# Exponentials moved from PSUM to SBUF in a softmax-pooling block on one NeuronCore, with DVE adding half of four chunks a sample, a later W2 and one more store queued

## The chip, the cores and the metric

The kernel runs on one core of one Trainium2 chip. The metric is device time in microseconds of the whole program: the median of several runs. Beside the plain runs there is one profiled execution, from which all rows come; its engines are PE (matmul; its weight loads stand apart as PEld), DVE (vector), ACT (scalar), POOL (GpSimd) and SP (which here only issues the large DMAs). SPq, ACTq and the like are the queues from which an engine issues.

## The reference

`x` has the shape (16, 256, 128, 128) in float32: 16 samples, 256 channels, 16384 positions. For each sample:

```python
xf = x.reshape(n, c, h * w)
logits = einsum('ncs,c->ns', xf, w1) + b1          # one logit a position
attn = softmax(logits, axis=-1)                     # over the 16384 positions
pooled = einsum('ncs,ns->nc', xf, attn)             # 256 numbers a sample
ctx = einsum('oc,nc->no', w2, pooled) + b2
out = x + ctx[:, :, None, None]
```

Every element of `x` is needed twice, for the pooling and for the sum at the end, and the sum needs a context that depends on the whole sample. A sample is 16.8 MB. It is read once and written once, so 268 MB go in and 268 MB go out.

## The kernel before, in words

The 256 channels lie on 128 partitions as two halves. `xs` is a ring of 13 slots in SBUF; a slot takes a group of 2048 positions of both halves (2 MB). A sample has 8 groups and 16 chunks of 1024 positions. `x` is added to in place in its slot, and the slot is stored from there.

For each chunk, PE multiplies the slot by `neg_w1`, a 128x128 tile per half in which every column holds the same negated weights (line 198), so that each partition of `logits` in PSUM (3 buffers of 1024) gets the same negated logits. DVE then adds the bias and takes the chunk's minimum in one pass over PSUM (line 284, `chunk_min`). ACT takes the exponential against that minimum, in place in PSUM, with the sum as accumulator (line 237, `chunk_exp`). DVE multiplies each half of the chunk by the exponentials and accumulates the product (line 293, `chunk_pool`: two passes, one operand in SBUF and one in PSUM). PE may write a logits buffer again when the chunk three before it is pooled (`chunk_pooled`).

DVE's order is the minimum of chunk k, then the pooling of chunk k-1, and so on. At the end of a sample `finish_pool` joins the 16 partial results with the weights that ACT makes (line 243), PE multiplies the pooled vector by `w2T` (`map_pooled`, line 208), and DVE makes the `context` (line 320). After that the sample's 16 chunks get their context added: half 0 by ACT (line 249, `add_context`; four chunks at once, the others one behind each exponential of the next sample), half 1 by POOL (line 174, all 16 chunks in order).

SP issues every large DMA from one list. It first issues the loads of 13 groups. The 13th waits until W2, which was loaded into that slot's place, has been transposed by PE (after chunk 5 of sample 0). Then for each group j SP waits until both halves are added, issues the store of j, waits until the store of j-1 has landed (line 160), and issues the load that goes into that slot. The four small loads (`w1`, `b1`, `w2`, `b2`) are issued by ACT at the start.

Of the kernel before, what the change touches and what calls it, by code (L numbers as in the profile page):

```python
# [5 lines left out]
def context_block_kernel(nc: bass.Bass, x: bass.AP, w1: bass.AP, b1: bass.AP, w2: bass.AP, b2: bass.AP,  # L6
# [18 lines left out]
    ROUND = 3  # L25
    LEAD = 4
    WARM_UPS = 12
    DONE = 16
    LAST = SAMPLES - 1
    W2_AT = 5  # L30
# [21 lines left out]
    with ExitStack() as ctx:  # L52
# [17 lines left out]
        neg_top = sb("neg_top", [P, ROUND])  # L70
        weights = sb("weights", [P, ROUND, CHUNKS])
        weighted = sb("weighted", [P, HALVES + 1, CHUNKS])
        total = sb("total", [P, ROUND])
        inverse = sb("inverse", [P, ROUND])
# [5 lines left out]

# [11 lines left out]
        w1_spread = sem("w1_spread")  # L92
        w1_ones = sem("w1_ones")
# [18 lines left out]
        first_half_added = sem("first_half_added")  # L112
        second_half_added = sem("second_half_added")
# [9 lines left out]
        def _(sp):  # L123
# [14 lines left out]

            def store(j):
                n, g = divmod(j, GROUPS)  # L140
                s = j % SLOTS
                if store_in_pieces(j):
                    for k in range(PER):
                        sp.wait_ge(first_half_added, j * PER + k + 1)
                        sp.wait_ge(second_half_added, j * PER + k + 1)
                        sp.dma_start(out_v[:, n, :, g * GROUP + k * CHUNK:g * GROUP + (k + 1) * CHUNK],
                                     xs[:, s, :, k * CHUNK:(k + 1) * CHUNK]).then_inc(slot_stored[s], DONE)
                else:
                    sp.wait_ge(first_half_added, (j + 1) * PER)
                    sp.wait_ge(second_half_added, (j + 1) * PER)  # L150
# [15 lines left out]
        def _(pool):  # L166
# [11 lines left out]
        def _(pe):  # L178
# [7 lines left out]
            def chunk_logits(n, k):  # L186
# [29 lines left out]
            pe.wait_ge(w1_spread, HALVES)  # L216
# [10 lines left out]
        def _(act):  # L227
            with nc.allow_non_contiguous_dma(reason="256 weights, 256 biases and 128 times a bias"):
                act.dma_start(w1_cols[:, :], w1.rearrange("(h p) -> p h", p=P)).then_inc(w1_loaded, DONE)
                act.dma_start(neg_b1[:, :], b1.to_broadcast([P, 1])).then_inc(b1_loaded, DONE)  # L230
                act.dma_start(w2_rows, w2.rearrange("(h p) c -> p h c", p=P)).then_inc(w2_loaded, DONE)
                act.dma_start(b2_cols[:, :], b2.rearrange("(h p) -> p h", p=P)).then_inc(b2_loaded, DONE)
# [127 lines left out]
```

## Time and profile before

| | |
|---|---|
| median of 3 runs | 1307.54 us (1305.98 to 1313.22) |
| profiled execution, its own time | 1314.7 us |
| its span, first to last instruction | 1312.8 us |
| PE / DVE / ACT / POOL busy | 77% / 71% / 44% / 55% |
| moved by DMA | 537.66 MB, 410 GB/s over the span |
| share of the main DMA queue | 98.6% of 16 engines' span |

The busy shares are averages over the start (sample 0 has no sums to add), the long middle and the end (the last sample has no next one beside it). The profiled execution lies 7.2 us above the median of the runs; its own time is 1.9 us above its span.

### The profile page before, as it was taken

To read this page: it belongs to the slowest core of one execution; us is meant where nothing else is said; L and a number is where in the kernel's file an instruction comes from. 1 tells how busy PE (TensorE), PEld (TensorE's weight loads), DVE (VectorE), ACT (ScalarE), POOL (GpSimd) and SP (SyncE) were. 2 spreads that over 40 slices of the span, in tenths; PEclk is the share of its full clock that TensorE was granted. 3 is DMA by queue.
4 is the path that set the end of the run, shared out by engine and by line. 5 is a ranking of instruction groups with operands and counts; after the bars stand their busy time and mean duration, and the time that the engine had idled before them with its cause. 6 is when DMAs were issued, how large, how long until landed. Compare 5 with 4: busy or idle time off the path is not lost.

```text
span 1312.8 us, 8033 instructions
## 1 busy us (share of the span) xinstructions
PE 1015.9 (77%) x2204; PEld 433.9 (33%) x2204; DVE 926.7 (71%) x1685; ACT 580.2 (44%) x785; POOL 723.4 (55%) x262
## 2 busy tenths in 40 slices
PE   9979797879778688777878778788777887778810
PEld 4333333324333333333323333333333333333310
DVE  6979696776767677666786767767667776677630
ACT  2355454435444454543535444354443544444450
POOL 0066573909458192763908548092670926719257
PEclk9989898998989899888998989899888998889865
DMA  9969999999999999999999999999999999999978
GB/s 360 420 238 401 427 424 416 427 420 427 426 427 429 425 428 426 428 427 427 428 426 426 426 422 427 426 424 420 395 410 405 417 418 405 419 400 417 411 295 364
DMA packets 76348, 537.66 MB, mean 410 GB/s; under 512 B 5136, under 2 KB 5392, under 8 KB 15888
## 3 DMA queue, kind: packets, MB, share of 16 engines
q1 hardware_dynamic: 75344, 536.89, 98.6%
q10 hardware_dynamic: 960, 0.26, 0.1%
q8 instruction: 18, 0.29, 0.1%
q14 instruction: 26, 0.21, 0.0%
HBM read 268.70 MB, written 268.44 MB: 409 GB/s over the span
## 4 chain that ended last, share of the span: by engine, by line
DMA 71%; PE 11%; DVE 7%; POOL 5%; issue 3%; SPq 2%; ACT 1%; POOLq 0%; DVEq 0%
DMA out_dram<-xs 65%; PE logits L198 10%; DMA xs<-in_x_dram 6%; DVE products L293 5%; POOL xs L174 5%; DVE logits L284 1%; PE mapped L208 1%; SPq L134 1%; SPq L136 0%; ACT xs L249 0%; ACT logits L237 0%; SPq L131 0%; POOLq L52 0%; DVE weighted L308 0%; DVE context L320 0%
## 5 line engine op out<-in xcount | busy, mean ns | idle before, releaser
L198 PE MATMUL logits<-xs,neg_w 128*128 128x512 f32 x2048 | 983.0, 635 | 133.4 <-DMA xs<-in_x_dram 126.2
L174 POOL TENSOR_SCALAR xs<-xs,context 128x1024 f32<-128x1024 f32 x256 | 722.7, 2844 | 581.7 <-DVE context L320 581.7
L198 PEld LDWEIGHTS logits<-xs,neg_w 128*128 128x128 f32 x2048 | 401.7, 203 | 702.0 <-issue 476.3
L293 DVE SCALAR_TENSOR_TENSOR products<-xs,logits 128x1024 f32<-128x1024 f32 x512 | 603.8, 1217 | 0.6
L237 ACT ACTIVATE logits<-logits,neg_max 128x1024 f32<-128x1024 f32 x256 | 278.6, 1088 | 594.7 <-DVE logits L284 594.7
L284 DVE TENSOR_SCALAR_CACHE_REDUCE logits<-logits,neg_b 128x1024 f32<-128x1024 f32 x256 | 330.5, 1291 | 294.7 <-PE logits L198 293.7
L249 ACT ACTIVATE xs<-xs,context 128x1024 f32<-128x1024 f32 x256 | 285.3, 1136 | 99.2 <-DVE context L320 99.2
L208 PE MATMUL mapped<-pooled,w2T 128*128 128x1 f32 x128 | 29.4, 351 | 109.5 <-DVE weighted L308 109.5
L208 PEld LDWEIGHTS mapped<-pooled,w2T 128*128 128x128 f32 x128 | 28.5, 328 | 122.3 <-issue 122.3
L237 ACT ACTIVATION_READ_ACCUMULATOR logits<-logits,neg_max 128x1 f32 x256 | 49.3, 193 | 0.0
L293 DVE DVE_READ_ACCUMULATOR products<-xs,logits 128x1 f32 x512 | 42.3, 83 | 0.0
L284 DVE DVE_READ_ACCUMULATOR logits<-logits,neg_b 128x1 f32 x256 | 36.3, 142 | 0.0
L320 DVE SCALAR_TENSOR_TENSOR context<-mapped,inverse,b_cols 128x2 f32<-128x2 f32 x16 | 3.5, 220 | 28.6 <-PE mapped L208 28.6
L215 PE MATMUL mapped<-xs 128*128 128x128 f32 x24 | 5.5, 428 | 1.5 <-POOL xs L169 1.5
L215 PEld LDWEIGHTS mapped<-xs 128*128 128x128 f32 x24 | 5.2, 331 | 1.5 <-POOL xs L169 1.5
L308 DVE SCALAR_TENSOR_TENSOR weighted<-pools,weights 128x16 f32<-128x16 f32 x32 | 4.4, 173 | 1.7
L243 ACT ACTIVATE weights<-neg_max,neg_top 128x16 f32<-128x16 f32 x16 | 4.7, 295 | 0.0
L270 DVE TENSOR_SCALAR neg_w<-neg_w,w_cols 128x128 f32<-128x128 f32 x2 | 0.5, 284 | 4.1 <-DMA w_cols<-in_L_conv_w_dram 4.1
L316 DVE RECIPROCAL inverse<-total 128x1 f32<-128x1 f32 x16 | 2.6, 164 | 0.7 <-DVE weighted L312 0.2
L300 DVE TENSOR_REDUCE neg_top<-neg_max 128x1 f32<-128x16 f32 x16 | 2.7, 170 | 0.5
L308 DVE DVE_READ_ACCUMULATOR weighted<-pools,weights 128x1 f32 x32 | 2.6, 82 | 0.2 <-issue 0.2
L312 DVE SCALAR_TENSOR_TENSOR weighted<-sums,weights 128x16 f32<-128x16 f32 x16 | 2.7, 170 | 0.0
(13 smaller groups left out, 5.7 us busy)
## 6 DMA issues: line engine op xcount, KB each, us to landing
out_dram<-xs SPq DMA_DIRECT2D x126, 2048.0 KB, 19.1
xs<-in_x_dram SPq DMA_DIRECT2D x110, 2048.0 KB, 14.7
xs<-in_x_dram SPq DMA_DIRECT2D x35, 1024.0 KB, 14.1
out_dram<-xs SPq DMA_DIRECT2D x4, 1024.0 KB, 4.0
xs<-in_x_dram SPq DMA_DIRECT2D x2, 512.0 KB, 4.8
xs<-in_L_conv_w_dram ACTq DMA_DIRECT2D x1, 256.0 KB, 10.2
w_cols<-in_L_conv_w_dram ACTq DMA_DIRECT2D x1, 1.0 KB, 4.4
neg_b<-in_L_conv_b_dram ACTq DMA_DIRECT2D x1, 0.5 KB, 6.5
```

The costliest lines, as they stand in the source:

```text
L134: sp.dma_start(xs[:, s], x_v[:, n, :, g * GROUP:(g + 1) * GROUP]).then_inc(slot_loaded[s], DONE)
L174: nc.gpsimd.tensor_scalar(resident(n, k, 1), resident(n, k, 1), context[:, n % ROUND, 1:2], None, ALU.add).then_inc(second_half_added, 1)
L198: last = nc.tensor.matmul(logits[:, c % LOGIT_BUFS, b * BANK:(b + 1) * BANK], neg_w1[:, h, :], resident(n, k, h, b * BANK, (b + 1) * BANK) ...
L208: last = nc.tensor.matmul(mapped[:, oh:oh + 1], w2T[:, ch, oh * P:(oh + 1) * P], pooled[:, n % ROUND, ch:ch + 1], start=(ch == 0), stop=(c ...
L215: nc.tensor.matmul(mapped[:, 0:P], identity, identity, start=True, stop=True)
L237: nc.scalar.activation(logits[:, c % LOGIT_BUFS, :], logits[:, c % LOGIT_BUFS, :], ACT.Exp, bias=neg_max[:, n % ROUND, k:k + 1], scale=-1. ...
L243: nc.scalar.activation(weights[:, n % ROUND, :], neg_max[:, n % ROUND, :], ACT.Exp, bias=neg_top[:, n % ROUND:n % ROUND + 1], scale=-1.0). ...
L249: nc.scalar.activation(resident(n, k, 0), resident(n, k, 0), ACT.Identity, bias=context[:, n % ROUND, 0:1], scale=1.0).then_inc(first_half ...
L284: nc.vector.tensor_scalar(y, y, neg_b1[:, 0:1], None, ALU.add, ALU.min, accum_out=neg_max[:, n % ROUND, k:k + 1]).then_inc(min_ready, 1)
L293: last = nc.vector.scalar_tensor_tensor(out=products[:, h, :], in0=resident(n, k, h), scalar=1.0, in1=logits[:, c % LOGIT_BUFS, :], op0=AL ...
L308: last = nc.vector.scalar_tensor_tensor(out=weighted[:, h, :], in0=pools[:, r, h, :], scalar=1.0, in1=weights[:, r, :], op0=ALU.mult, op1= ...
L320: nc.vector.scalar_tensor_tensor(out=context[:, r, :], in0=mapped[:, 0:HALVES], scalar=inverse[:, r:r + 1], in1=b2_cols[:, :], op0=ALU.mul ...
```

## The change

The change does five things. (1) ACT writes the exponentials to `exps`, two buffers in SBUF, and PE waits for ACT's exponential (`exp_ready`) before it writes a logits buffer again. The product passes of DVE read both operands from SBUF; the first writes its product to `products`, the second over the exponentials. ACT gets a wait on `chunk_pooled` for its buffer. (2) DVE adds half 1 of a sample's first four chunks (`add_urgent`, right behind the context); POOL adds the other twelve. SP waits on one or the other semaphore. (3) The loads of `w2` and `b2` are issued by ACT behind its first exponential, and PE transposes W2 after chunk 10. (4) `neg_w1` is one column a half, read by PE as a stationary operand that is broadcast to 128 columns, and the memset and the two spreading passes on DVE are replaced by one tiny pass. (5) SP waits, after the store of j, for that of j-2, and issues the load for that slot. Scratch tiles are packed more tightly and the small per-sample tiles have 2 rounds in place of 3.

```diff
-    ROUND = 3
+    EXP_BUFS = 2
+    ROUND = 2
     LEAD = 4
+    QUEUED = 2
+    URGENT = 4
-    W2_AT = 5
+    W2_AT = 10
...
-        products = sb("products", [P, HALVES, CHUNK])
-        w1_cols = sb("w1_cols", [P, HALVES])
-        neg_w1 = sb("neg_w1", [P, HALVES, P])
+        exps = sb("exps", [P, EXP_BUFS, CHUNK])
+        products = sb("products", [P, CHUNK])
+        neg_w1 = sb("neg_w1", [P, HALVES])
...
+            def wait_added(n, k):
+                sp.wait_ge(first_half_added, n * CHUNKS + k + 1)
+                if k < URGENT:
+                    sp.wait_ge(urgent_half_added, n * URGENT + k + 1)
+                else:
+                    sp.wait_ge(second_half_added, n * (CHUNKS - URGENT) + k - URGENT + 1)
...
             for j in range(TOTAL):
                 store(j)
-                if j > 0 and j - 1 + SLOTS < TOTAL:
-                    sp.wait_ge(slot_stored[(j - 1) % SLOTS], stores_signalled(j - 1))
-                    load(j - 1 + SLOTS)
+                if QUEUED <= j < TOTAL - SLOTS + QUEUED:
+                    sp.wait_ge(slot_stored[(j - QUEUED) % SLOTS], stores_signalled(j - QUEUED))
+                    load(j - QUEUED + SLOTS)
...
                 pool.wait_ge(context_ready, n + 1)
-                for k in range(CHUNKS):
+                for k in range(URGENT, CHUNKS):
...
                 if c >= LOGIT_BUFS:
-                    pe.wait_ge(chunk_pooled, c + 1 - LOGIT_BUFS)
+                    pe.wait_ge(exp_ready, c + 1 - LOGIT_BUFS)
...
-                        last = nc.tensor.matmul(logits[:, c % LOGIT_BUFS, b * BANK:(b + 1) * BANK], neg_w1[:, h, :],
+                        last = nc.tensor.matmul(logits[:, c % LOGIT_BUFS, b * BANK:(b + 1) * BANK],
+                                                neg_w1[:, h:h + 1].to_broadcast([P, P]),
...
-                nc.scalar.activation(logits[:, c % LOGIT_BUFS, :], logits[:, c % LOGIT_BUFS, :], ACT.Exp,
+                if c >= EXP_BUFS:
+                    act.wait_ge(chunk_pooled, c + 1 - EXP_BUFS)
+                nc.scalar.activation(exps[:, c % EXP_BUFS, :], logits[:, c % LOGIT_BUFS, :], ACT.Exp,
...
                     chunk_exp(n, k)
+                    if n == 0 and k == 0:
+                        act.dma_start(w2_rows, w2.rearrange("(h p) c -> p h c", p=P)).then_inc(w2_loaded, DONE)
...
-            nc.vector.memset(neg_w1[:, :, :], -1.0).then_inc(w1_ones, 1)
...
+            nc.vector.tensor_scalar(neg_w1[:, :], neg_w1[:, :], -1.0, None, ALU.mult).then_inc(w1_negated, 1)
...
-                for h in range(HALVES):
-                    last = nc.vector.scalar_tensor_tensor(out=products[:, h, :], in0=resident(n, k, h), scalar=1.0,
-                                                          in1=logits[:, c % LOGIT_BUFS, :], op0=ALU.mult,
-                                                          op1=ALU.mult, accum_out=pools[:, n % ROUND, h, k:k + 1])
+                for h, scratch in enumerate((products[:, :], exps[:, c % EXP_BUFS, :])):
+                    last = nc.vector.scalar_tensor_tensor(out=scratch, in0=resident(n, k, h), scalar=1.0,
+                                                          in1=exps[:, c % EXP_BUFS, :], op0=ALU.mult, op1=ALU.mult,
+                                                          accum_out=pools[:, n % ROUND, h, k:k + 1])
...
+            def add_urgent(n):
+                dve.wait_ge(context_ready, n + 1)
+                for k in range(URGENT):
+                    nc.vector.tensor_scalar(resident(n, k, 1), resident(n, k, 1), context[:, n % ROUND, 1:2], None,
+                                            ALU.add).then_inc(urgent_half_added, 1)
...
                 finish_pool(n)
+                add_urgent(n)
```

## Rows read from the trace of the kernel before

**Rows 1.** The page: DMA's rate in 40 slices of the span.

```profile
GB/s 360 420 238 401 427 424 416 427 420 427 426 427 429 425 428 426 428 427 427 428 426 426 426 422 427 426 424 420 395 410 405 417 418 405 419 400 417 411 295 364
```

**Rows 2.** Windows from context to context: busy time of each engine, granted clock, DMA.

```profile
core 0: us, PE busy (x) PEld busy (x) DVE busy (x) ACT busy (x) POOL busy (x), PEclk, DMA share, GB/s
0.00:75.70 75.70, 65.50 (x165) 30.73 (x166) 59.25 (x109) 20.77 (x34) 0.69 (x6) 0.97 0.90 364
...
298.20:923.10 624.90, 502.22 (x1080) 212.64 (x1080) 456.84 (x825) 288.12 (x390) 361.37 (x128) 0.92 1.01 426
923.10:1260.50 337.40, 259.96 (x552) 111.47 (x552) 236.40 (x437) 146.09 (x199) 180.69 (x64) 0.89 1.00 407
1260.50:1312.80 52.30, 0.00 (x0) 0.00 (x0) 0.12 (x1) 16.72 (x16) 45.16 (x16) 0.50 0.78 323
```

**Rows 3.** Windows around the first context, same columns.

```profile
72.00:74.00 2.00, 0.22 (x2) 0.25 (x2) 1.79 (x11) 0.00 (x0) 0.00 (x0) 0.50 0.00 0
85.00:90.00 5.00, 4.76 (x11) 1.82 (x10) 5.00 (x11) 3.22 (x4) 5.00 (x2) 1.00 0.43 171
```

**Rows 4.** Waits of SP's queue: in total, times, longest.

```profile
SPq L134 <- DMA out_dram<-xs: 870.8, 99, 10.7
...
SPq L145 <- POOL xs L174: 66.1, 4, 37.5
```

**Rows 5.** Groups of instructions: busy us, mean ns of one, idle before.

```profile
L198 PE MATMUL logits<-xs,neg_w 128*128 128x512 f32 x2048 | 983.0, 635 | 133.4 <-DMA xs<-in_x_dram 126.2 <-DVE products L293 5.8
L174 POOL TENSOR_SCALAR xs<-xs,context 128x1024 f32<-128x1024 f32 x256 | 722.7, 2844 | 581.7 <-DVE context L320 581.7
...
L249 ACT ACTIVATE xs<-xs,context 128x1024 f32<-128x1024 f32 x256 | 285.3, 1136 | 99.2 <-DVE context L320 99.2
```

**Rows 6.** The product passes (groups) while POOL rests, 20 to 65 us.

```profile
L293 DVE SCALAR_TENSOR_TENSOR products<-xs,logits 128x1024 f32<-128x1024 f32 x25 | 29.5, 1217 | 0.0
```

**Rows 7.** The same group while POOL adds, 76 to 121 us.

```profile
L293 DVE SCALAR_TENSOR_TENSOR products<-xs,logits 128x1024 f32<-128x1024 f32 x20 | 23.6, 1217 | 0.0
```

**Rows 8.** DVE's timeline behind the first context, up to its first product passes.

```profile
75.72 0.22 DVE L320 SCALAR_TENSOR_TENSOR context<-mapped,inverse,b_cols 128x2 f32<-128x2 f32 x1 [1.80 <-PE mapped L208]
80.72 1.29 DVE L284 TENSOR_SCALAR_CACHE_REDUCE logits<-logits,neg_b 128x1024 f32<-128x1024 f32 x1 [4.78 <-PE logits L198]
...
84.15 1.29 DVE L284 TENSOR_SCALAR_CACHE_REDUCE logits<-logits,neg_b 128x1024 f32<-128x1024 f32 x1 [2.08 <-PE logits L198]
...
85.36 1.22 DVE L293 SCALAR_TENSOR_TENSOR products<-xs,logits 128x1024 f32<-128x1024 f32 x1
...
86.50 1.22 DVE L293 SCALAR_TENSOR_TENSOR products<-xs,logits 128x1024 f32<-128x1024 f32 x1
```

**Rows 9.** POOL's timeline, last sample: its 16 adds in one row.

```profile
1260.72 45.16 POOL L174 TENSOR_SCALAR xs<-xs,context 128x1024 f32<-128x1024 f32 x16 [37.77 <-DVE context L320]
```

**Rows 10.** The chain that ended last: one chunk of PE; the end of a sample.

```profile
102.52 3.70 PE logits L198 x8
...
1255.57 2.38 DVE products L293 x4
1258.46 1.85 PE mapped L208 x8
```

**Rows 11.** SP's timeline: last first loads, first stores, last stores.

```profile
23.18 18.22 SPq L134 DMA_DIRECT2D xs<-in_x_dram  x5
78.98 3.19 SPq L146 DMA_DIRECT2D out_dram<-xs  x2
...
1230.73 8.99 SPq L151 DMA_DIRECT2D out_dram<-xs  x4
1263.63 3.19 SPq L146 DMA_DIRECT2D out_dram<-xs  x2
1272.10 34.23 SPq L151 DMA_DIRECT2D out_dram<-xs  x7
```

More of the change, by code:

```diff
@@ L69, in context_block_kernel @@
         pools = sb("pools", [P, ROUND, HALVES, CHUNKS])
-        neg_top = sb("neg_top", [P, ROUND])
+        smalls = sb("smalls", [P, 3, ROUND])
+        neg_top, total, inverse = (smalls[:, i, :] for i in range(3))
         weights = sb("weights", [P, ROUND, CHUNKS])
-        weighted = sb("weighted", [P, HALVES + 1, CHUNKS])
-        total = sb("total", [P, ROUND])
-        inverse = sb("inverse", [P, ROUND])
         pooled = sb("pooled", [P, ROUND, HALVES])
@@ L91, in context_block_kernel @@
         identity_made = sem("identity_made")
-        w1_spread = sem("w1_spread")
-        w1_ones = sem("w1_ones")
+        w1_negated = sem("w1_negated")
         b1_negated = sem("b1_negated")
@@ L112, in context_block_kernel @@
         first_half_added = sem("first_half_added")
+        urgent_half_added = sem("urgent_half_added")
         second_half_added = sem("second_half_added")
@@ L143, in store @@
                     for k in range(PER):
-                        sp.wait_ge(first_half_added, j * PER + k + 1)
-                        sp.wait_ge(second_half_added, j * PER + k + 1)
+                        wait_added(n, g * PER + k)
                         sp.dma_start(out_v[:, n, :, g * GROUP + k * CHUNK:g * GROUP + (k + 1) * CHUNK],
@@ L148, in store @@
                 else:
-                    sp.wait_ge(first_half_added, (j + 1) * PER)
-                    sp.wait_ge(second_half_added, (j + 1) * PER)
+                    wait_added(n, g * PER + PER - 1)
                     sp.dma_start(out_v[:, n, :, g * GROUP:(g + 1) * GROUP], xs[:, s]).then_inc(slot_stored[s], DONE)
@@ L215, in _ @@
                 nc.tensor.matmul(mapped[:, 0:P], identity, identity, start=True, stop=True)
-            pe.wait_ge(w1_spread, HALVES)
+            pe.wait_ge(w1_negated, 1)
             for n in range(SAMPLES):
@@ L228, in _ @@
             with nc.allow_non_contiguous_dma(reason="256 weights, 256 biases and 128 times a bias"):
[L229 removed]
+                act.dma_start(neg_w1[:, :], w1.rearrange("(h p) -> p h", p=P)).then_inc(w1_loaded, DONE)
                 act.dma_start(neg_b1[:, :], b1.to_broadcast([P, 1])).then_inc(b1_loaded, DONE)
[L231 to L232 removed]
             def chunk_exp(n, k):
@@ L257, in _ @@
                     chunk_exp(n, k)
+                    if n == 0 and k == 0:
+                        act.dma_start(w2_rows, w2.rearrange("(h p) c -> p h c", p=P)).then_inc(w2_loaded, DONE)
+                        with nc.allow_non_contiguous_dma(reason="256 biases"):
+                            act.dma_start(b2_cols[:, :], b2.rearrange("(h p) -> p h", p=P)).then_inc(b2_loaded, DONE)
                     if n > 0 and k + LEAD < CHUNKS:
@@ L307, in finish_pool @@
                 for h in range(HALVES):
-                    last = nc.vector.scalar_tensor_tensor(out=weighted[:, h, :], in0=pools[:, r, h, :], scalar=1.0,
+                    last = nc.vector.scalar_tensor_tensor(out=products[:, h * CHUNKS:(h + 1) * CHUNKS], in0=pools[:, r, h, :], scalar=1.0,
                                                           in1=weights[:, r, :], op0=ALU.mult, op1=ALU.mult,
@@ L311, in finish_pool @@
                 last.then_inc(pooled_ready, 1)
-                nc.vector.scalar_tensor_tensor(out=weighted[:, HALVES, :], in0=sums[:, r, :], scalar=1.0,
+                nc.vector.scalar_tensor_tensor(out=products[:, HALVES * CHUNKS:(HALVES + 1) * CHUNKS], in0=sums[:, r, :], scalar=1.0,
                                                in1=weights[:, r, :], op0=ALU.mult, op1=ALU.mult,
```

4 lines of the change are left out of this document (removed).

## The prediction, made before the changed kernel was run

> **What bounds the kernel now.** I read the windows from context to context first. From 298.2 to 923.1 us the DMA share is 1.01 and the rate 426 GB/s [rows 2]; POOL makes 128 adds there, 16 a sample, so these are 8 samples of 78.1 us each. The next 64 adds are 4 samples of 84.4 us at 407 GB/s, with the DMA share still 1.00. No engine comes near its limit in the middle: DVE is busy 456.8 of 624.9 us, PE 502.2. The reader is to see that the middle is set by transfers and that each engine has about a quarter of its time free there.
>
> The places where DMA rests are the start and the end. The rate in 40 slices falls to 238 GB/s in the third and to 295 in the last but one [rows 1]. Around the first context DMA does nothing from 72 to 74 us, and its share is 0.43 from 85 to 90 us [rows 3]: the 13 slots are full and no sum is ready. From the last context to the end, 52.3 us, the share is 0.78 [rows 2]. SP's queue mostly waits for stores of its own (870.8 us, which costs nothing while DMA is full), but four times it waits for POOL, 66.1 us in all, the longest 37.5 us [rows 4].
>
> The second thing to read is how much one engine does for a chunk. DVE starts a minimum at 84.15 us, the first product pass at 85.36 and the second at 86.50 [rows 8], so a chunk costs it 1.21 + 1.14 + 1.14 = 3.49 us. PE needs 3.70 us a chunk [rows 10]. POOL's 16 adds take 45.16 us, 2.82 us each [rows 9]. DMA gives 78.1 / 16 = 4.88 us a chunk. So DVE has 1.4 us a chunk to spare, and what uses that up makes it the bound.
>
> **The change part by part.**
>
> *Exponentials in SBUF.* The number of passes stays. ACT now writes SBUF; its nearest row is the add, 1136 ns with both sides in SBUF [rows 5], and 16 of them hide behind DVE. ACT's new wait on a pooled chunk is met beforehand: DVE's minimum of chunk k, for which ACT waits anyway, stands behind the pooling of k-2 in DVE's order. PE may refill a logits buffer one exponential after the minimum, about 2.3 us sooner; its waits on DVE's products are 5.8 us in the whole span [rows 5], about 0.4 us a sample, and hidden in the middle.
>
> The unknown is the product pass itself. In every row of before it has one operand in SBUF and one in PSUM, and it takes 1217 ns while POOL rests and 1217 ns while POOL adds [rows 6, 7]. After the change both operands are streams from SBUF, beside POOL's adds, which also read SBUF. No large DVE instruction of the trace has that form, so the price has two ends.
>
> Lower end: the pass stays at its step of 1.14 us beside POOL, as in rows 6 and 7, and DVE's 16 chunks fit into 78.1 us as before. Cost nothing. A gain below 1217 ns would be worth nothing in the middle either, where DMA ends last.
>
> Upper end: a pass and an add of POOL exclude each other. POOL's adds are twelve now, 12 x 2.82 = 33.8 us a sample. DVE's first pass comes 9.42 us after the context (85.36 against 75.72 + 0.22) [rows 8]. By then POOL has begun its fourth add, which ends 11.4 us after the context; eight are left. If pass and add take turns, a chunk costs 2 x (2.82 + 1.14) = 7.92 us, with the minimum hidden behind POOL, and uses up two adds: four chunks, 31.7 us. The other twelve run at PE's 3.70 us: 44.4 us. Joining the sample takes 2.8 us (from the end of the passes, 1255.57 + 2.38, to POOL's start at 1260.72) [rows 9, 10]. The period is 11.4 + 31.7 + 44.4 + 2.8 = 90.3 us. If DVE's two passes stay together and POOL gets in only during the minimum, a chunk costs 2.82 + 2.28 = 5.10 us and uses up one add: 11.4 + 8 x 5.10 + 8 x 3.70 + 2.8 = 84.6 us. Both are above 78.1, so compute would set the end in all 15 later samples. What is late next then: ACT's adds stand behind exponentials that wait for pooled chunks, and SP's stores behind those adds, but the slots they free are wanted only five groups later.
>
> Which end? The rows that are nearest differ in just the operand that moves, so they don't decide. I take the upper end as somewhat likelier: the pass needs two elements a step from the memory in which POOL is working, where it needed one. That is a judgment. The Trainium skill (SBUF — State Buffer, Who interferes with whom) says that a DVE instruction with two SBUF inputs and a GpSimd instruction that reads SBUF don't run together, and that the second waits for the whole of the first. By that rule the period is the 84.6 to 90.3 us above, and by rows 6 and 7 carried over it is 78.1; no run here yet shows such a pair.
>
> *DVE adds half 1 of four chunks.* No row has this pass. DVE's minimum does as many elements in 1.21 us and ACT's add takes 1136 ns [rows 5, 8]; I take 1.2 us, so 4.8 us a sample. Behind them on DVE stands the next sample's first minimum, which in before idles 4.78 us for PE's logits [rows 8]. That idle time is the cover; without it the cost is 4.8 us a sample, still inside DVE's spare time. Below, a pass of half that time changes nothing. POOL gets through a sample in 33.8 in place of 45.2 us.
>
> At the start the first store was issued at 78.98 us [rows 11], 3.04 us after the context; with ACT's 1.14 and DVE's 1.2 us it can go at 1.5: -1.5 us. The second group waited for POOL's fourth add; now it is ready 4.9 us after the context, and the 0.43 share of 85 to 90 us (2.9 us of rest) [rows 3] shrinks, though group 2 waits for ACT's add behind the exponential of chunk 1 at about 87.8 us: -2 us.
>
> At the end the last seven stores are paced by POOL: 34.23 us from the first issue to the last [rows 11]. With POOL done at 33.9 us, the eight stores of 2.1 MB are paced by DMA: 16.8 MB at 407 to 426 GB/s [rows 2] is 39.4 to 41.2 us, say 40.3. With 1.5 us to the first issue and 2.0 for a store beside its bytes (in before the last issue ends at 1306.3 [rows 11], and the span 6.5 us later, 4.9 of them for 2.1 MB; 0.4 for the issue itself), the tail is 43.8 in place of 52.3 us: -8.5.
>
> *W2 later.* 262 kB leave the first loads: at 420 GB/s 0.6 us. With PE's 0.4 us above, the first context comes 1.0 us sooner, at 74.9. SP now waits for the transposes of chunk 10, at about 49 us, to issue the 13th load; in before it was issued by 41.4 us (23.18 + 18.22) [rows 11]. The transfers already queued last until about 65 us (12 of 13 loads, all ended by 72 [rows 3]), so the wait is covered by some 15 us; without that cover it costs 5 us once.
>
> *w1 as a broadcast operand.* Three small DVE passes of less than 0.3 us each become one, ahead of a first load that is later anyway: nothing. The weight loads may read a broadcast column at another speed; PE's 635 ns a matmul overlap them [rows 5], and up to twice their time I count nothing.
>
> *Deeper queue.* In the middle DMA is already full (share 1.01), so it gives nothing. At the end it costs: the last load is issued behind one more store, 2.1 MB or 4.9 us at 426 GB/s. In before four stores were left when the last loads had gone (1230.73 us) [rows 11]; now three cover the last sample's computing.
>
> **The sum.** With exclusion, against the profiled execution: 74.9 to the first context, 15 periods of 87.4 us (the middle between 84.6 and 90.3, since nothing decides who goes first), 43.8 for the tail, 1.9 around the span: 74.9 + 1311 + 43.8 + 1.9 = 1432 us. Its ends are 1390 and 1475. The profiled execution lies 7.2 us over the median because of its 407 GB/s stretch; when compute sets the period that stretch is hidden, so I take nothing off.
>
> **The rivals.**
>
> *Passes and adds don't disturb each other.* Then the middle stays with DMA, and -1.0 - 1.5 - 2.0 - 8.5 + 4.9 = -8.1 us. Taken off the median, since this case keeps DMA's rates: 1299 us. Without the queue's 4.9 us it is 1294; with half of the tail's gain 1304. For it: rows 6 and 7. Against it: they hold no second SBUF operand. It decides from a pass that stays under 1.14 + 0.5 us beside POOL (the spare 1.4 us a chunk, less the adds): then it ends on the faster side.
>
> *POOL keeps its place for all its adds.* The passes wait 33.9 us, and the sample takes 33.9 + 16 x 3.70 + 2.8 = 95.9 us: 74.9 + 1439 + 43.8 + 1.9 = 1560 us. For it: POOL's adds follow without a gap (16 in 45.16 us) [rows 9].
>
> *DVE becomes the bound by its own work.* 16 x 3.49 + 4.8 + 2.8 = 63.4 us a sample, under 78.1: no time of its own, it is the first rival.
>
> **How the numbers follow.** Exclusion with turns of any kind 0.53 (1390 to 1475 is its own range), POOL keeping its place 0.05, no disturbance 0.42. A measurement tells about 0.5% from no change, 1301 to 1314 us. Of the 0.42, 0.30 lie below 1301 and 0.12 inside. So faster 0.30, same 0.12, slower 0.58. The predicted time is that of exclusion, 1432 us. The range has to reach the undisturbed case: 1296 to 1476 leaves out 1560 and its like (0.05), some of the turns above 1476 (0.03), and the undisturbed runs below 1296 (0.08).
>
> **What would show it.** Right: product passes that start late or last 2 us and more while POOL adds and 1.14 us once it is done, the DMA share in the middle falling to about 0.9, periods of 84 to 91 us. Wrong: product passes of 1.2 us beside POOL and periods of 78 us; then the gain must be seen in the tail, 44 in place of 52 us, and in the gap at 72 us. The tail's step is wrong if the last stores are still 5.6 us apart, the queue's if DMA has no rest before the last context, and W2's if DMA rests ahead of 65 us.

## The result and the profile after

The median went from 1308.82 us (4 runs, on the same chip) to 1292.49 us (4 runs, 1291.2 to 1292.81): ratio 0.9883, interval 0.9849 to 0.9918, so 1.2% faster. The prediction said 1432 us, range 1296 to 1476. The time lies below the range, on the side of the rival in which passes and adds don't disturb each other (1299 us).

The windows of the kernel after, at about the same places (columns as in [rows 2]):

```profile
0.00:73.00 73.00, 63.65 (x165) 31.97 (x166) 58.24 (x108) 20.75 (x34) 0.68 (x6) 0.95 0.94 377
...
295.40:928.20 632.80, 500.78 (x1086) 217.34 (x1085) 500.57 (x872) 289.43 (x392) 324.94 (x96) 0.91 1.01 426
928.20:1247.60 319.40, 255.70 (x548) 111.92 (x547) 250.76 (x437) 144.70 (x196) 162.84 (x48) 0.89 0.98 413
1247.60:1291.00 43.40, 0.00 (x0) 0.00 (x0) 4.39 (x5) 16.73 (x16) 35.20 (x12) 0.50 0.94 387
```

The middle holds 96 adds of POOL, which are now 8 samples, at 426 GB/s and share 1.01. Its bounds count adds: POOL rests at the end of each sample, so a bound can lie ahead of the context that it stands for. Here 928.2 us does so by 0.8 us; in [rows 2] 923.1 us does so by 7.3. The contexts themselves, before and after:

```profile
930.37 0.22 DVE L320 SCALAR_TENSOR_TENSOR context<-mapped,inverse,b_cols 128x2 f32<-128x2 f32 x1 [1.79 <-PE mapped L208]
...
928.96 0.22 DVE L326 SCALAR_TENSOR_TENSOR context<-mapped,smalls,b_cols 128x2 f32<-128x2 f32 x1 [1.80 <-PE mapped L214]
```

From context to context the 8 samples take 79.0 us each before (298.3 to 930.4) and 79.2 us after (295.2 to 929.0), at the same rate, so DMA still sets them. The time came from the other stretches. The first context starts at 72.8 us, 2.9 us earlier than in [rows 8], the four samples before the last context take 318.4 us where they took 330.0, and the tail is 43.4 us where it was 52.3 [rows 2]. The profiled execution before lies 7.2 us above its median, so not all of these 11.6 us need be the change's.

DMA's rate in 40 slices, and the engines' shares of the chain that ended last:

```profile
GB/s 360 419 328 402 426 425 421 426 421 427 424 427 427 427 426 427 428 422 425 427 426 428 426 427 428 426 427 427 428 426 426 427 426 424 416 425 425 425 277 405
...
DMA 52%; DVE 23%; PE 10%; issue 7%; POOL 6%; ACT 1%; SPq 0%; POOLq 0%; DVEq 0%
```

Against [rows 1] the third slice has risen from 238 to 328, and the slices from the 29th to the 38th, which lay at 395 to 419, are at 416 to 428. The last but one has fallen from 295 to 277. From 85 to 90 us, where DMA's share was 0.43 [rows 3], it is 0.92:

```profile
85.00:90.00 5.00, 5.00 (x13) 2.26 (x12) 5.00 (x9) 2.55 (x4) 5.00 (x2) 1.00 0.92 374
```

The groups that the prediction turned on:

```profile
L179 POOL TENSOR_SCALAR xs<-xs,context 128x1024 f32<-128x1024 f32 x192 | 646.2, 3383 | 635.3 <-DVE context L326 635.3
...
L299 DVE SCALAR_TENSOR_TENSOR products<-xs,exps 128x1024 f32<-128x1024 f32 x256 | 318.3, 1243 | 0.6
```

and the adds by tile (shortest / median / longest in ns, first and last start):

```profile
L179 POOL TENSOR_SCALAR xs<-xs,context x192: 2837/3514/4882, 73.1 to 1280.1; 128x1024 f32<-128x1024 f32 x192
L333 DVE TENSOR_SCALAR xs<-xs,context x64: 740/1134/1609, 73.0 to 1250.5; 128x1024 f32<-128x1024 f32 x64
```

The first product pass takes 1243 ns in the mean, where it took 1217 [rows 6, 7]; 13 of the 512 passes are longer than 1.3 us, the longest 2.1. POOL's add is the one that grew: from 2844 ns [rows 5] to a median of 3514. So something is shared, and POOL is the one that pays. It has 79 us a sample for about 41 us of adds, and little waits for it: in all, SP waited for POOL 36.8 us.

### The profile page after: what moved, and what is told of

Read it like the earlier page. It is cut to its first block, busy times and chain, and to the rows that moved or that the text cites. A ratio compares the mean times of both kernels' runs of the same rounds, so it can differ in the third digit from the quotient of the medians.

```text
span 1291.0 us, 8284 instructions
## 1 busy us (share of the span) xinstructions
PE 1005.1 (78%) x2204; PEld 443.3 (34%) x2204; DVE 999.8 (77%) x1747; ACT 580.1 (45%) x785; POOL 646.8 (50%) x198
## 4 chain that ended last, share of the span: by engine, by line
DMA 52%; DVE 23%; PE 10%; issue 7%; POOL 6%; ACT 1%; SPq 0%; POOLq 0%; DVEq 0%
DMA xs<-in_x_dram 26%; DMA out_dram<-xs 25%; PE logits L203 8%; DVE products L299 8%; DVE exps L299 6%; DVE logits L290 6%; POOL xs L179 6%; DVE xs L333 3%; PE mapped L214 2%; DVE products L314 0%; POOLq L55 0%; ACT exps L243 0%; ACT xs L255 0%; DVE context L326 0%; SPq L134 0%
## 5 line engine op out<-in xcount | busy, mean ns | idle before, releaser
L203 PE MATMUL logits<-xs,neg_w 128*128 128x512 f32 x2048 | 972.2, 635 | 127.5 <-DMA xs<-in_x_dram 127.5
L179 POOL TENSOR_SCALAR xs<-xs,context 128x1024 f32<-128x1024 f32 x192 | 646.2, 3383 | 635.3 <-DVE context L326 635.3
L203 PEld LDWEIGHTS logits<-xs,neg_w 128*128 128x128 f32 x2048 | 411.0, 204 | 675.9 <-issue 490.5
L243 ACT ACTIVATE exps<-logits,neg_max 128x1024 f32<-128x1024 f32 x256 | 285.0, 1113 | 583.3 <-DVE logits L290 583.3
L299 DVE SCALAR_TENSOR_TENSOR products<-xs,exps 128x1024 f32<-128x1024 f32 x256 | 318.3, 1243 | 0.6
L299 DVE SCALAR_TENSOR_TENSOR exps<-xs,exps 128x1024 f32<-128x1024 f32 x256 | 313.7, 1226 | 0.0
L333 DVE TENSOR_SCALAR xs<-xs,context 128x1024 f32<-128x1024 f32 x64 | 70.0, 1154 | 0.6
L243 ACT ACTIVATION_READ_ACCUMULATOR exps<-logits,neg_max 128x1 f32 x256 | 49.3, 193 | 0.0
L299 DVE DVE_READ_ACCUMULATOR products<-xs,exps 128x1 f32 x256 | 20.7, 81 | 0.0
L299 DVE DVE_READ_ACCUMULATOR exps<-xs,exps 128x1 f32 x256 | 20.6, 81 | 0.0
```

The source lines that it names most:

```text
L179: nc.gpsimd.tensor_scalar(resident(n, k, 1), resident(n, k, 1), context[:, n % ROUND, 1:2], None, ALU.add).then_inc(second_half_added, 1)
L243: nc.scalar.activation(exps[:, c % EXP_BUFS, :], logits[:, c % LOGIT_BUFS, :], ACT.Exp, bias=neg_max[:, n % ROUND, k:k + 1], scale=-1.0, a ...
L299: last = nc.vector.scalar_tensor_tensor(out=scratch, in0=resident(n, k, h), scalar=1.0, in1=exps[:, c % EXP_BUFS, :], op0=ALU.mult, op1=AL ...
L333: nc.vector.tensor_scalar(resident(n, k, 1), resident(n, k, 1), context[:, n % ROUND, 1:2], None, ALU.add).then_inc(urgent_half_added, 1)
```

## The experiments

Each kernel ran beside the kernel before on the same chip; ratios are to it, with a 95% interval. The kernel before had medians of 1305.19 to 1308.53 us in these comparisons, so runs of different comparisons are better compared by their ratios than by their medians. The first question was which part carries the gain, the second why the passes did not stall.

**1. Exponentials back in PSUM.** The kernel after, but ACT writes PSUM again, DVE multiplies by the exponentials there, and PE waits for the pooled chunk as before.

```diff
-                nc.scalar.activation(exps[:, c % EXP_BUFS, :], logits[:, c % LOGIT_BUFS, :], ACT.Exp,
+                nc.scalar.activation(logits[:, c % LOGIT_BUFS, :], logits[:, c % LOGIT_BUFS, :], ACT.Exp,
-                    pe.wait_ge(exp_ready, c + 1 - LOGIT_BUFS)
+                    pe.wait_ge(chunk_pooled, c + 1 - LOGIT_BUFS)
```

> The changed kernel with the exponentials back in PSUM, PE waiting for the pooled chunk again; all else as changed. Theory: the SBUF operand of the product passes slows POOL alone (3383 ns an add), never DVE, and the end is set by DMA; so POOL's adds go back to 2.84 us, and the time stays within 3 us of the changed kernel's 1292.5 (the first context comes 1 to 2 us later, near 75). Rival: the sooner release of PSUM carries much of the gain; then the time is 1298 or more.

Measured 1294.02 us, ratio 0.9905 (0.9883 to 0.9927). POOL's add has its old length again; by tile:

```profile
L179 POOL TENSOR_SCALAR xs<-xs,context x192: 2836/2842/3772, 75.1 to 1281.3; 128x1024 f32<-128x1024 f32 x192
```

The second stream from SBUF costs POOL 0.67 us an add. The end is 1.5 us later without it, with overlapping intervals: nothing that can be told from zero.

**2. No adds on DVE.** The kernel after with `URGENT = 0`: POOL adds all 16 chunks.

```diff
-    URGENT = 4
+    URGENT = 0
```

> The changed kernel with POOL adding half 1 of all 16 chunks again, none on DVE; all else as changed. Theory: DVE's adds carry most of the gain, in the tail (43.4 back to 52 us) and at the first stores (2 to 4 us): 1302 to 1305. Rival: the gain is in the middle (426 GB/s to the end) and the tail's part is lost again to the later last context: 1295 or less.

Measured 1310.47 us, ratio 1.0034 (1.0017 to 1.0051). SP's waits and DMA's rate:

```profile
SPq L141 <- POOL xs L176: 583.8, 90, 29.6
...
GB/s 360 420 247 387 427 425 416 425 425 427 426 427 428 426 427 426 427 427 426 428 426 426 426 428 425 427 407 426 419 412 415 408 426 407 415 412 383 411 283 364
```

Without DVE's four adds the change loses some 18 us and is slower than before. SP waits for POOL 90 times, the third slice falls to 247, and late slices of 383 to 419 are there again, as in [rows 1].

**3. The adds on DVE alone.** The kernel before with nothing but DVE's four adds a sample.

```diff
+    URGENT = 4
-                for k in range(CHUNKS):
+                for k in range(URGENT, CHUNKS):
...
+                add_urgent(n)
```

> The kernel before with DVE adding half 1 of four chunks a sample, and nothing else of the change. Theory: this part carries the change: tail 43.5 in place of 52.3 us, first stores sooner, and the last context not delayed by a deeper queue, so 1290 to 1295. Rival: the deeper queue or the early release of PSUM is needed for half of it: 1298 or more.

Measured 1291.86 us, ratio 0.9905 (0.9882 to 0.9929): 13.3 us faster by the medians, and the interval overlaps that of the whole change. The last context comes at 1243.4 us of a span of 1289.1, so the tail is 45.7 us, 6.6 less than in [rows 2]; the third slice holds 294 GB/s in place of 238, which in slices of 32 us is 1.7 MB or 3.9 us at 426 GB/s. That leaves some 3 us to the late slices.

**4. Eight adds on DVE.** The kernel after with `QUEUED = 1` and `URGENT = 8`.

```diff
-    QUEUED = 2
-    URGENT = 4
+    QUEUED = 1
+    URGENT = 8
```

> The changed kernel with one store queued and DVE adding half 1 of eight chunks in place of four. Theory: with four, only the first two groups and the tail's pace were late, and both are mended (the tail is paced by DMA), so more adds on DVE bring nothing: 1289 to 1292. Rival: POOL's pace at the head of each sample still holds back stores: 1284 to 1287. Other rival: eight adds delay the next sample's first minimum and with it the last contexts: 1293 or more.

Measured 1291.85 us, ratio 0.9888 (0.9858 to 0.9919). Run 7 is the same with four adds on DVE (ratio 0.9871, 0.9845 to 0.9898). Four more adds bring nothing: with four, the tail is already set by the eight stores.

**5. Exponentials in SBUF alone.** The kernel after with `URGENT = 0`, `QUEUED = 1` and W2 at the start; what is left of the change is the place of the exponentials, the sooner release of the logits buffer and `w1` as one column.

```diff
-    QUEUED = 2
-    URGENT = 4
+    QUEUED = 1
+    URGENT = 0
-    W2_AT = 10
+    W2_AT = 5
```

> The kernel before with the exponentials in SBUF, w1 broadcast and the tighter tiles, but POOL adding all 16 chunks, W2 early and one store queued. Theory: the passes slow POOL's adds (3.3 us and more, 16 in about 53 us in place of 45), and stores at the head of a sample wait for POOL, so it is slower than before by 1 to 5 us. Rival: the sooner release of PSUM brings the first context 2 us forward and that stays: 2 us faster than before.

Measured 1299.64 us, ratio 0.9962 (0.9932 to 0.9992): about 6 us faster by the medians and 5 by the ratio, against my theory, which had it slower. POOL's 16 adds now take 51 to 55 us of a sample, but for the last, and the first context comes at 73.1 us.

**6. The same with the late release.** As 5, but PE waits for the pooled chunk before it writes a logits buffer again.

```diff
-                    pe.wait_ge(exp_ready, c + 1 - LOGIT_BUFS)
+                    pe.wait_ge(chunk_pooled, c + 1 - LOGIT_BUFS)
```

> The run with the exponentials in SBUF alone, but PE waits for the pooled chunk again before it writes a logits buffer. Theory: the 6 us of that run come from PE, which no longer waits for DVE's two passes while samples 0 and 1 are bound by computing (contexts at 73.4 and 139.6 in place of 76.0 and 144.8); so the contexts go back to 75 and 144 and the time to 1304 to 1311. Rival: the gain lies in w1 as a broadcast operand or in the passes: 1299 to 1301 again.

Measured 1305.38 us, ratio 0.9984 (0.9958 to 1.0011). By the medians the 6 us of run 5 are gone. By the ratios 2.9 us are, and the intervals overlap, so the time alone doesn't show what the release is worth. The traces show where it acts. The chain that ended last, within the first sample, of this kernel (start, us, what):

```profile
18.49 3.69 PE logits L200 x8
...
23.55 1.09 DVE products L294 x2
24.64 1.16 DVE exps L294 x2
25.84 3.70 PE logits L200 x8
```

and the same with the sooner release, run 5:

```profile
14.62 13.77 PE logits L200 x32
...
39.98 1.26 DVE logits L285 x2
41.24 1.09 DVE products L294 x2
42.33 0.31 DVE exps L294
...
43.48 1.26 DVE logits L285 x2
```

With the late release PE's chunk and DVE's pooling take turns: 7.35 us from one chunk of PE to the next but one, 3.67 a chunk. With the sooner release PE makes four chunks in 13.77 us, 3.44 each, and then DVE sets the pace, 3.50 us from minimum to minimum. Sixteen chunks gain 16 x 0.17 = 2.7 us: the first context comes at 73.1 us instead of 75.8, the second sample's first add at 139.64 instead of 145.13.

**7. Queue of one.** The kernel after with `QUEUED = 1`.

```diff
-    QUEUED = 2
+    QUEUED = 1
```

> The changed kernel with SP waiting for the store before (j-1) as in the kernel before; all else as changed. Theory 1: the deeper queue only delays the last loads, and DMA's 11 us of rest before the last context shrinks by 4.9: 1288. Theory 2: the deeper queue is what keeps the rate at 426 GB/s after 920 us, where the kernel before had 395 to 423; then the rate falls again there and the time is 1296 to 1305.

Measured 1290.28 us (1285.11 to 1292.87), ratio 0.9871 (0.9845 to 0.9898). That is 2.2 us under the kernel after by the medians, and inside its interval.

**8. Queue of two alone.** The kernel before with SP waiting for the store of j-2.

```diff
-                if j > 0 and j - 1 + SLOTS < TOTAL:
-                    sp.wait_ge(slot_stored[(j - 1) % SLOTS], stores_signalled(j - 1))
-                    load(j - 1 + SLOTS)
+                if 2 <= j < TOTAL - SLOTS + 2:
+                    sp.wait_ge(slot_stored[(j - 2) % SLOTS], stores_signalled(j - 2))
+                    load(j - 2 + SLOTS)
```

> The kernel before with two stores queued and nothing else. Theory: the last context moves back by one store and POOL paces the tail as before: 4 to 5 us slower than before. Rival: a deeper queue keeps DMA's rate even after 920 us and wins back more than that: 3 to 8 us faster than before.

Measured 1312.4 us, ratio 1.0048 (1.0022 to 1.0075): 6.8 us slower.

**9. Two stores queued, but one at the end.** The kernel after, where SP lags two stores behind until group 103 and one store for the last loads (`lagged` gives the number of loads due).

```diff
-                if QUEUED <= j < TOTAL - SLOTS + QUEUED:
-                    sp.wait_ge(slot_stored[(j - QUEUED) % SLOTS], stores_signalled(j - QUEUED))
-                    load(j - QUEUED + SLOTS)
+                for i in range(lagged(j - 1), lagged(j)):
+                    sp.wait_ge(slot_stored[i % SLOTS], stores_signalled(i))
+                    load(i + SLOTS)
```

> The changed kernel with two stores queued up to group 103 and one from there on. Theory: the last load goes out one store sooner, DMA's rest before the last context shrinks from 11 us to about 6, and the rest of the span keeps the changed kernel's even rate: 1287 to 1288, narrower than the run with one store throughout (1285 to 1293). Rival: the last context is set by computing and not by the last load: 1292.

Measured 1289.85 us (1288.88 to 1293.87), ratio 0.9891 (0.987 to 0.9911). Windows just before the last context, of the kernel after:

```profile
1235.00:1240.00 5.00, 3.45 (x9) 1.19 (x7) 5.00 (x10) 1.21 (x2) 0.00 (x0) 1.00 0.62 262
1240.00:1245.00 5.00, 0.00 (x0) 0.00 (x0) 4.86 (x10) 1.40 (x3) 0.00 (x0) 0.82 0.09 38
1245.00:1250.00 5.00, 1.83 (x8) 1.78 (x8) 3.10 (x11) 2.35 (x3) 2.29 (x1) 0.50 0.10 38
```

and of this one, whose last context comes at 1243.5 us:

```profile
1240.00:1245.00 5.00, 1.84 (x8) 1.78 (x8) 3.03 (x12) 1.24 (x2) 1.18 (x1) 0.50 0.26 108
```

In the kernel after DMA rests for 0.38 x 5 + 0.91 x 5 + 0.90 x 5 = 11 us while DVE finishes the last sample; the single lag at the end leaves some 4 us of rest. Of these 7 us 2.6 arrive in the median and none in the ratio (0.9883 for the kernel after): nothing that can be told from zero.

**10. The last load ahead of its store.** As 9, and from group 114 on SP has no lag, so the last loads are issued before the next store.

```diff
+    LAST_LOADS = 114
```

> As the run that goes to one store at group 104, and for the last load no store at all is queued ahead: SP waits for the store whose slot it takes and issues the load before the next store. Theory: another store (4.9 us) is left to cover the last sample's computing, against about 2 us in which DMA has nothing queued: 1284 to 1286. Rival: the empty queue costs as much as it brings: 1288 or more.

Measured 1290.87 us, ratio 0.9893 (0.9874 to 0.9912). DMA's share is 1.01 from 1220 us up to the last context, but two late slices fall to 387 and 362 GB/s. In the second of them lies a rest that the kernel after doesn't have there:

```profile
1210.00:1220.00 10.00, 6.33 (x15) 2.67 (x14) 7.89 (x14) 5.34 (x7) 0.00 (x0) 0.97 0.76 227
```

So part of what the rest before the last context gave back, the emptier queue took; the slice of 387 has share 0.99 and stays unexplained.

**11. W2 early.** The kernel after with W2 and its bias among the first loads and `W2_AT = 5`.

```diff
-    W2_AT = 10
+    W2_AT = 5
```

> The changed kernel with W2 loaded at the start and transposed after chunk 5, as before; all else as changed. Theory: 262 kB are back in the first loads, the first context is 0.6 us later, nothing else moves: 1293. Rival: the first loads are slowed by more than their bytes, because the small loads stand between them: first context 2 us later and 1294 to 1295.

Measured 1292.51 us, ratio 0.9896 (0.987 to 0.9921): no difference. The first context comes at 73.5 instead of 72.8 us.

**12. POOL behind DVE's adds.** The kernel after, where POOL starts when DVE's four adds are done.

```diff
                 pool.wait_ge(context_ready, n + 1)
+                pool.wait_ge(urgent_half_added, (n + 1) * URGENT)
```

> The changed kernel with POOL starting its twelve adds only when DVE has done its four. Theory: DVE's add next to POOL is slowed, as POOL's is (the shortest took 740 ns, the median 1134); without POOL all four take 0.75 us or less, 3 us together in place of 4.4, and the last sample's twelve adds on POOL take 33.9 in place of 35.2 us. Rival: 1.13 us is the pass's own time at one element a clock, and only the first of a row is short: 4.4 us again. The time stays at 1292.5 either way.

One run, 1292.81 us. The adds by tile:

```profile
L334 DVE TENSOR_SCALAR xs<-xs,context x64: 746/748/754, 72.7 to 1249.0; 128x1024 f32<-128x1024 f32 x64
```

An add of DVE alone takes 748 ns. Beside POOL its adds alternate; the timeline of the kernel after at the first context:

```profile
73.05 0.75 DVE L333 TENSOR_SCALAR xs<-xs,context 128x1024 f32<-128x1024 f32 x1
73.72 1.61 DVE L333 TENSOR_SCALAR xs<-xs,context 128x1024 f32<-128x1024 f32 x1
```

So an add of POOL keeps an add of DVE off for 1.61 - 0.75 = 0.86 us, of the 2.84 us that it takes.

**13. Which operand.** The kernel after, but DVE multiplies by the logits in PSUM while ACT still writes the exponentials to SBUF, so the pooled vector is made without the exponentials. PE waits for the pooled chunk again, since the logits are read longer.

```diff
-                    pe.wait_ge(exp_ready, c + 1 - LOGIT_BUFS)
+                    pe.wait_ge(chunk_pooled, c + 1 - LOGIT_BUFS)
...
-                                                          in1=exps[:, c % EXP_BUFS, :], op0=ALU.mult, op1=ALU.mult,
+                                                          in1=logits[:, c % LOGIT_BUFS, :], op0=ALU.mult, op1=ALU.mult,
```

> The changed kernel where ACT still writes the exponentials to SBUF, but DVE's passes multiply with the logits in PSUM; the pooled vector is thus made without the exponentials. Theory: POOL is slowed by DVE's second stream from SBUF and not by ACT's writes, so its adds go back to a median of 2842 ns. Rival: ACT's 128x1024 writes to SBUF slow POOL: still 3500 ns.

One run, 1296.99 us. POOL's adds by tile:

```profile
L179 POOL TENSOR_SCALAR xs<-xs,context x192: 2834/2841/3773, 75.2 to 1284.3; 128x1024 f32<-128x1024 f32 x192
```

They are as short as in run 1. ACT's writes to SBUF don't lengthen them; DVE's second stream from SBUF does.

**14. Adds of 2048.** The kernel after, but POOL adds a whole group at once: the same elements in 6 instructions a sample.

```diff
-                for k in range(URGENT, CHUNKS):
-                    nc.gpsimd.tensor_scalar(resident(n, k, 1), resident(n, k, 1), context[:, n % ROUND, 1:2], None,
-                                            ALU.add).then_inc(second_half_added, 1)
+                for g in range(URGENT // PER, GROUPS):
+                    half = xs[:, (n * GROUPS + g) % SLOTS, 1, :]
+                    nc.gpsimd.tensor_scalar(half, half, context[:, n % ROUND, 1:2], None,
+                                            ALU.add).then_inc(second_half_added, PER)
```

> The changed kernel with POOL adding a whole group of 2048 elements in one instruction, 6 in place of 12 a sample. Theory: an add of POOL keeps a DVE pass with two SBUF streams off for only about 0.85 us of its 2.84 (DVE's second add of a sample takes 1.61 in place of 0.75 us), and by waiting falls into DVE's minimum (1.21 us) where it meets no pass; with 2048 elements the hold is 1.7 us, longer than the minimum, so passes of about 1.7 us and more appear beside POOL, some one a POOL instruction, where there were 13 long ones in all. The time stays at 1292.5 plus or minus 2. Rival: passes simply go first and never wait: still 1219 ns throughout. Other rival: the whole instruction keeps the pass off: passes of up to 5 us.

Measured 1375.92 us, ratio 1.0523 (1.0477 to 1.0568). Groups, then DVE's timeline in one sample:

```profile
L300 DVE SCALAR_TENSOR_TENSOR products<-xs,exps 128x1024 f32<-128x1024 f32 x256 | 392.9, 1535 | 2.6
L300 DVE SCALAR_TENSOR_TENSOR exps<-xs,exps 128x1024 f32<-128x1024 f32 x256 | 311.2, 1216 | 0.0
```

```profile
488.07 18.29 DVE L334 TENSOR_SCALAR xs<-xs,context 128x1024 f32<-128x1024 f32 x4
...
513.28 3.52 DVE L300 SCALAR_TENSOR_TENSOR products<-xs,exps 128x1024 f32<-128x1024 f32 x1
516.73 1.21 DVE L300 SCALAR_TENSOR_TENSOR exps<-xs,exps 128x1024 f32<-128x1024 f32 x1
```

Here the bound is DVE, as the prediction had it for the changed kernel: the samples follow at 83.0 us (POOL's first adds at 156.03, 239.07 and 322.12 us), and DVE has 74% of the chain that ended last. The passes are the smaller part of it. In three chunks of a sample the first pass waits for POOL, twice 2.3 us and once 0.8, 5.4 us together. DVE's four adds take 18.3 us in place of 4.4, 13.9 us more.

**15. Adds of 512.** As 14, in 24 instructions of 512.

```diff
+                    for b in range(CHUNK // BANK):
+                        part = resident(n, k, 1, b * BANK, (b + 1) * BANK)
+                        last = nc.gpsimd.tensor_scalar(part, part, context[:, n % ROUND, 1:2], None, ALU.add)
+                    last.then_inc(second_half_added, 1)
```

> The changed kernel with POOL adding in instructions of 512 elements, 24 in place of 12 a sample. Theory: the hold goes with the size, 0.43 us, so DVE's slowed adds take about 1.2 in place of 1.5 to 1.6 us, and no pass is longer than 1.7 us. Rival: the hold is a fixed start of a POOL instruction: adds of 1.5 to 1.6 us again.

One run, 1300.61 us. DVE's adds and POOL's by tile:

```profile
L335 DVE TENSOR_SCALAR xs<-xs,context x64: 753/1129/1183, 72.8 to 1255.9; 128x1024 f32<-128x1024 f32 x64
L181 POOL TENSOR_SCALAR xs<-xs,context x384: 1556/2117/3608, 72.9 to 1289.8; 128x512 f32<-128x512 f32 x192
```

DVE is kept off for 0.4 us a time, and POOL needs 55 to 59 us for a sample's adds beside the passes (67 in the first sample). Shorter adds are kinder to DVE and dearer for POOL.

## Why the prediction was wrong

**The step that failed** is the upper end of the product pass: "a pass and an add of POOL exclude each other", priced so that each waits for the whole of the other, 2.82 us. The exclusion is there: POOL's adds grow from 2842 to 3514 ns when the second operand moves to SBUF (runs 1 and 13), and DVE's own adds go from 748 to 1134 or 1609 ns beside POOL (run 12). Its size and its loser were wrong. An add of 1024 elements keeps a pass off for 0.9 us at most, not 2.82, and POOL waits for the passes.

The 13 long passes of the kernel after show the hold itself. Two of them, each below the add that it met:

```profile
1099.09 2.84 POOL L179 TENSOR_SCALAR xs<-xs,context 128x1024 f32<-128x1024 f32 x1
...
1099.19 2.08 DVE L299 SCALAR_TENSOR_TENSOR products<-xs,exps 128x1024 f32<-128x1024 f32 x1
```

```profile
719.59 2.84 POOL L179 TENSOR_SCALAR xs<-xs,context 128x1024 f32<-128x1024 f32 x1
...
720.39 1.39 DVE L299 SCALAR_TENSOR_TENSOR products<-xs,exps 128x1024 f32<-128x1024 f32 x1
```

One pass starts 0.10 us behind the add and the other 0.80, yet both end 2.18 to 2.19 us behind its start. Less the pass's own 1.22 us, each was let go 0.96 us after the add began. It is 0.96 to 0.97 us in 11 of the 13; in the other two the add had itself waited 1.0 to 1.1 us, and the 0.96 us count from the end of that wait. The rest of the add ran beside passes, and neither grew.

POOL waits for the whole of a pass. Single adds of POOL in the kernel after, and DVE in the same stretch:

```profile
94.57 3.51 POOL L179 TENSOR_SCALAR xs<-xs,context 128x1024 f32<-128x1024 f32 x1
...
98.07 3.52 POOL L179 TENSOR_SCALAR xs<-xs,context 128x1024 f32<-128x1024 f32 x1
```

```profile
94.16 1.22 DVE L299 SCALAR_TENSOR_TENSOR exps<-xs,exps 128x1024 f32<-128x1024 f32 x1
...
95.31 1.28 DVE L290 TENSOR_SCALAR_CACHE_REDUCE logits<-logits,neg_b 128x1024 f32<-128x1024 f32 x1
...
96.51 1.22 DVE L299 SCALAR_TENSOR_TENSOR products<-xs,exps 128x1024 f32<-128x1024 f32 x1
```

The add that starts at 94.57 is 0.67 us longer than 2.84, and 0.74 us were left of the pass that ran. Behind the first two adds of each sample it is so throughout: an add that starts outside a pass takes 2.84 us, and one that starts within grows by what is left of that pass, or of both, within 0.13 us (in two cases POOL got in between the two). So POOL goes in step with DVE, one add per chunk of 3.50 us. The minimum, which reads PSUM alone, leaves 1.20 us open in each chunk; an add that waited for a pass starts with the minimum, its 0.96 us fit, and the next pass takes 1.22 us as ever.

Run 14 bears it out from the other side: with 2048 elements the hold is several us and no longer fits, and passes of 3.52 us appear. That its period of 83.0 us lies near the prediction's 84.6 is chance: most of the excess comes from DVE's adds, which the prediction had at 4.8 us a sample, and not from the passes. Of the prediction's two turn-takings it was the second, with the passes together and POOL in the minimum; only its term of 2.82 us a chunk should have been nothing.

The prediction also read its baseline 1 us short: its 78.1 and 84.4 us a sample rest on the bound at 923.1 us, and from context to context they are 79.0 and 82.5. The 84.6 to 90.3 us of the turns lie above either, so the forecast doesn't hang on it.

The Trainium skill (SBUF — State Buffer, Who interferes with whom and Summary: rules for kernel authors) names as the condition two SBUF inputs on DVE beside a GpSimd instruction that reads SBUF, and runs 1 and 13 agree for DVE's side of it. Its statement that the second one to issue is blocked until the first finishes holds here for POOL behind a pass, and not for a pass behind an add of 1024, which waits through 0.96 us of 2.84 at most. Exclusion had 0.53 of the chances in the prediction, though no row of before showed the pair.

**The rival's sum.** Undisturbed was forecast at -8.1 us; measured are -16.3. By its terms:

- Tail: forecast 43.8 us, measured 43.4. Right, and by the mechanism named: eight stores paced by DMA, share 0.94 over the tail and 1.01 from 1255 to 1290 us. The sign named against it was a poor one. The last stores are still issued 5.6 us apart, in step with POOL, but DMA has earlier stores to move all the while:

```profile
1277.35 0.37 SPq L156 DMA_DIRECT2D out_dram<-xs  x1
1282.99 0.37 SPq L156 DMA_DIRECT2D out_dram<-xs  x1
...
1255.00:1290.00 35.00, 0.00 (x0) 0.00 (x0) 0.00 (x0) 9.38 (x10) 27.92 (x10) 0.50 1.01 417
```

- First gap: forecast -1.5 and -2 us. The share from 85 to 90 us is 0.92 in place of 0.43 [rows 3], and the third slice holds 2.8 MB more, 6.5 us at 426 GB/s. Undersized, partly because the first context is also earlier.
- First context: forecast 1.0 us earlier, measured 2.9. PE's sooner refill was put at 0.4 us. The mistake was to take 3.70 us a chunk [rows 10] for what PE needs: it was PE in turns with DVE. PE alone needs 3.44, and DVE's 3.49 us, which the prediction had worked out, became the pace of the first sample (run 6). Alone, the release brings the second context 5.5 us forward, but in the time no more than 3 to 6 us that are not clear of noise (runs 5 and 6); inside the change, where DVE's adds already fill the gap, 1.5 us that can't be told from zero (run 1).
- Deeper queue: forecast +4.9. Alone it costs 6.8 us (run 8, interval 2.9 to 9.8), and DMA does rest for 11 us ahead of the last context, as was said. Inside the change, taking it back gave 2.2 and 2.6 us by the medians (runs 7 and 9), inside the scatter; the cost is not shown there.
- W2: forecast a gain of 0.6 us in the first context; 0.7 seen, nothing in the median (run 11). SP's wait for the transposes is 4.5 us and hidden, as forecast: DMA's share from 45 to 65 us is 1.02.
- DVE's adds: taken at 1.2 us each, 748 ns alone and 1.1 in the median beside POOL. DVE had the room either way, as the prediction said.

**What carried the gain** is one of the five parts. DVE's four adds give 13.3 us alone and some 18 within the change; the others together give or take a few. In run 3 about 10 us of it are the tail and the first gap. The rest is the late stretch, where several kernels in which POOL makes all 16 adds (runs 2, 5 and 8, and the kernel before) have slices of 383 to 419 GB/s with DMA's share at 1.00 (0.96 in the slice of 383). The profile of run 6 has none of them although POOL adds 16 there too, and it is that kernel's fastest execution of 12 (1299.72 to 1316.56 us). Those of runs 4, 7, 9 and 10 have a few such slices although DVE adds there. So the stretch differs from one execution to the next; that DVE's adds keep it away is not shown, and why the transfers are slower in it stays open.

No run beats the kernel after by more than the scatter: 1289.85 us in run 9 and 1290.28 in run 7 are 0.2% below it.

## What to carry to other kernels

When two engines share something, ask for how long an instruction holds it and whether the other engine has an instruction per cycle that doesn't need it: a hold that fits into that opening costs the engine with time to spare and nobody else, and one that is longer costs the bound. A price that no row shows should be measured by the length of the holding instruction, for its size can turn the sign (1024 elements: 1292 us, 2048: 1376). Where DMA is full in the middle, look for the gain where it rests, behind the first sum and the last: a few sums made by a second engine right behind the context were worth more here than everything else together.

## What the runs showed of the hardware that was not expected

The hold that an add of POOL puts on DVE is not in proportion to its length. A product pass is let go 0.54 us after the start of an add of 512 elements (12 of the 15 long passes of run 15) and 0.96 us after that of 1024; with 2048 passes of 3.52 us in place of 1.22 appear. Against DVE's own adds the hold is 0.4 us for 512 elements and 0.86 for 1024, while with 2048 an add of DVE takes 5.9 us in place of 0.75, against an add of POOL of 5.4 to 5.9 us. What sets it was not tried.

A DVE add with both sides in SBUF takes 748 ns for 1024 elements a partition, where its minimum over PSUM takes 1.20 us and its pass with two operands 1.14 us from start to start.

PE reads a single column broadcast as the stationary operand at no cost: 204 ns a weight load in the kernel after, 203 before, and 635 ns a matmul in both.
